# A mixture-of-experts and attention kernel: one weight split, two low cuts and four weight saves are put in other places

## The chip, the core and the metric

The kernel runs on one core of a Trainium2 chip. The metric is the time of one execution in microseconds, measured on the device. The engines of the core are TensorE (PE), VectorE (DVE), ScalarE (ACT), GpSimd (POOL) and SyncE (SP); each works through its own list of instructions in order, and they wait for each other on semaphores. SP computes nothing here: it issues DMAs.

## The reference

A block over 2048 tokens of 512 numbers: half an expert layer, a linear-recurrence attention, and half of the same expert layer again.

```python
x = x + 0.5 * _L0_ffn_ref(_layernorm(x), ...)    # 8 experts, top 2 of them for each token
x = x + _L0_attn_ref(_layernorm(x), ...)         # projections, convolution, scan over time, gate, projection
x = x + 0.5 * _L0_ffn_ref(_layernorm(x), ...)    # the same weights as the first
```

The expert layer scores each token against 8 experts, takes the best two with a softmax of their scores, and for each of them computes `silu(x @ w1 + b1) @ w2 + b2` with 352 hidden numbers. All inputs are float32.

## The kernel before

Products of float32 quality are made of float16 halves: every operand is split into a high half (the value rounded to float16) and a low half (what is left over), and PE adds three products. So each weight of an expert has to be split once before it is used. A split expert is a tile of 128 partitions by 2 x 2944 float16 numbers, 1472 KB.

The program has two expert layers (phase 0 and 1) with the attention between them. Phase 0 does the following.

The weights come in. SP loads the eight experts one by one into three staging buffers (`weights_in`), so expert e waits until expert e - 3 is split. Experts 0 and 1 are split by DVE (`split_low`). For experts 2 and 3, ACT makes the high half (`split_high`) and PE makes the low half in six column cuts each, twelve low pieces n = 0 to 11 (`low_piece`, L696 on PE): value minus high half into a PSUM bank, which ACT then empties with the second `low_piece` (L1087). The first eight pieces share four banks, so piece 4 waits until piece 0 is evacuated. For experts 4 to 7, ACT makes the high half and DVE the low half in six cuts each (`low_cut`, L1439, cuts n = 0 to 23). Expert 4's high half is one whole instruction ahead of the evacuations on ACT (L1407); those of experts 5 to 7 are made in halves inside the slot loop (`half_high`).

The routing. PE counts the tokens of each expert, DVE derives a position for every token and expert, and PE turns that order around with two groups of sixteen small products (L723, in `route`). On PE the low pieces stand between these: pieces 0 to 7, first sixteen products, pieces 8 and 9, last sixteen products, pieces 10 and 11. The last sixteen release DVE (L1512), which makes the list of slots; POOL's first gather needs that list.

The slot loop. The 39 slot tiles of 128 rows are gathered by POOL from DRAM into two buffers, and 4 tiles later their results are scattered. For tile t, PE transposes the rows (`xt`), ACT and DVE split them (`x_high`, `x_low`), PE multiplies up (`up`, which for tile t < 8 waits until expert t is split), DVE adds the bias, ACT applies silu, PE transposes again (`ht`), ACT and DVE split (`h_high`, `h_low`), PE multiplies down (`down`), DVE scales the output (`y_out`). The semaphore m_xt counts transposed tiles and starts at 2. The gather of tile t + 2 waits for the transpose of tile t, since both use one buffer. The first 8 tiles are written out; DVE's cuts of experts 4 to 7 stand in their gaps, four to a tile (`cut`). Then come 12 loop turns of two tiles, each with one piece of the attention weights at its end: SP loads it into one buffer, ACT makes the high half (L1149, signals a_hi), DVE the low half (L1577, signals a_lo).

The saves. Phase 1 needs the split weights again, but the attention uses their place. So SP stores every split expert to DRAM (`w_saved`) in `slot_weights` (L395): when all are split, eight turns of saving expert j, waiting for a_lo, and loading piece j, then four turns without a save. a_lo starts at 1, so the first two saves and the first piece don't wait for each other.

Of the kernel before, what the change touches and what calls it, by code (L numbers as in the profile page):

```python
# [27 lines left out]
E, HID = 8, 352  # L28
# [17 lines left out]
PIECES = (KD * NCOL + 2 * PAIRS * D) // BLOCK  # L46
OWN = 2
# [16 lines left out]
BYPE = 2  # L64
AHEAD = 8
CUTS = [(at, min(CH, FW - at)) for at in range(0, FW, CH)]
HALVES = ((0, 3 * CH), (3 * CH, FW))
LATER = OWN + BYPE
LOW_BANKS = (6, 7, 0, 1)
FIRST_BANKS = {2: 5, 3: 3}  # L70
BY_PE = (2, 5, 8, 11, 14)
# [30 lines left out]
def build(nc, x_in, ffn_w, gate_wT, gate_bias, b1, att_w, conv, rms_w, turns, out):  # L102
    ctx = ExitStack()
    with ctx:
# [13 lines left out]
        w_saved = dram("w_saved", (E, P, 2 * FW), F16)  # L118
# [67 lines left out]
        wexp, wexp2 = (w.rearrange("p (e w) -> p e w", e=E) for w in wflat)  # L186
# [116 lines left out]
        w_ready = sem("w_ready")  # L303
        w_diff = sem("w_diff")
        w_low = sem("w_low")
        w_save = sem("w_save")
        w_back = [sem(f"w_back{e}") for e in range(E)]
        a_in = sem("a_in")
        a_hi, a_lo = sem("a_hi"), sem("a_lo")
# [20 lines left out]
        m_xt, m_z, m_ht, m_y = (sem(n) for n in ("m_xt", "m_z", "m_ht", "m_y"))  # L330
# [44 lines left out]
        def _(sp):  # L375
# [6 lines left out]
            def weights_in(e):  # L382
                if OWN <= e - STAGES < LATER:
                    sp.wait_ge(w_low, len(CUTS) * (e - STAGES - OWN + 1))
                elif e >= STAGES:
                    sp.wait_ge(w_ready, e - STAGES + 1 - (BYPE if e - STAGES >= LATER else 0))
                if e == LATER + 2:
                    sp.wait_ge(m_xt, 3)
# [5 lines left out]

            def slot_weights():  # L395

                def turn(j, keep=False):
                    if keep:
                        sp.dma_start(w_saved[bass.ds(j, 1), :, :].rearrange("a p w -> p (a w)"),
                                     wexp[:, bass.ds(j, 1), :].rearrange("p a w -> p (a w)")).then_inc(w_save, 16)  # L400
                    sp.wait_ge(a_lo, j + 1)
                    sp.dma_start(apiece, att_w[bass.ds(j, 1), :, :].rearrange("a p w -> p (a w)")).then_inc(a_in, 16)

                sp.wait_ge(s_slotg, 1)
                sp.wait_ge(w_ready, E - BYPE)
                sp.wait_ge(w_low, len(CUTS) * BYPE)
                with sp.Fori(0, E) as j:
                    turn(j, True)
                with sp.Fori(E, PIECES) as j:
                    turn(j)  # L410

            def tiles_landed(k, n):
# [242 lines left out]
        def _(pe):  # L655
# [40 lines left out]
            def low_piece(e, i):  # L696

                n = len(CUTS) * (e - OWN) + i
                at, w = CUTS[i]
                b = LOW_BANKS[n % (4 if n < AHEAD else 2)]  # L700
                pe.wait_ge(w_hi, e - OWN + 1)
# [378 lines left out]
        def _(act):  # L1080
            ch = Chain(act, actc)

            def split_high(e):
                act.wait_ge(w_in[e % STAGES], 16 * (e // STAGES + 1))
                act.activation(wexp[:, e, 0:FW], wstage[:, e % STAGES], ACT.Copy, scale=WSCALE).then_inc(w_hi, 1)

            def low_piece(e, i):  # L1087
                n = len(CUTS) * (e - OWN) + i
                at, w = CUTS[i]
                b = LOW_BANKS[n % (4 if n < AHEAD else 2)]  # L1090
                act.wait_ge(w_diff, n + 1)
                act.activation(wexp[:, e, FW + at:FW + at + w], bank[b][:, 0:w], ACT.Copy, scale=WSCALE).then_inc(w_low, 1)
# [311 lines left out]
            act.wait_ge(s_dm, 1)  # L1404
            act.activation(th, dm, ACT.Tanh, scale=0.5).then_inc(s_tanh, 1)
            split_high(OWN + 1)
            split_high(LATER)  # L1407
            for e in range(OWN, LATER):
                for i in range(len(CUTS)):
                    low_piece(e, i)  # L1410
            slots(0)
            attention()
            attention_end()
# [6 lines left out]
        def _(v):  # L1420
# [18 lines left out]
            def low_cut(e, i):  # L1439
                at, w = CUTS[i]  # L1440
                v.wait_ge(w_hi, BYPE + 1 + (0 if e == LATER else 2 * (e - LATER) - (1 if at < HALVES[1][0] else 0)))
                last = v.scalar_tensor_tensor(wexp[:, e, FW + at:FW + at + w], wstage[:, e % STAGES, at:at + w], WSCALE,  # L1442
# [105 lines left out]
            def slots(ph):  # L1548
                o = SLOT_TILES * ph

                def x_low(t, par):
                    v.wait_ge(m_xh, o + t + 1)
                    v.tensor_tensor(xl[:, par], bank[par][:, :], xh[:, par], ALU.subtract).then_inc(m_xl, 1)  # L1553

                def add_bias(t, par):
                    ev = v.value_load(tile_exp[0:1, bass.ds(t, 1)], min_val=0, max_val=E - 1)
                    v.wait_ge(m_z, o + t + 3)
                    v.wait_ge(m_h, o + t + 1)
                    v.scalar_tensor_tensor(z[:, par], bank[2 + par][:, 0:HID], UNSCALE, b1_bc[:, bass.ds(ev * HID, HID)],  # L1559
                                           ALU.mult, ALU.add).then_inc(m_zb, 1)  # L1560

                def h_low(t, par):
                    v.wait_ge(m_hh, o + t + 1)
                    v.tensor_tensor(hl[:, par].rearrange("p a b -> p (a b)"), bank[4 + par][:, 0:KH * P],  # L1564
                                    hh[:, par].rearrange("p a b -> p (a b)"), ALU.subtract).then_inc(m_hl, 1)

                def y_out(t, j, par):
                    v.wait_ge(m_y, o + t + 3)

                    if not (ph == 0 and isinstance(j, int) and j == 0):  # L1570
                        v.wait_ge(y_st[par], 16 * ((SLOT_TILES // 2 + 1 - par) * ph + j))
                    v.tensor_scalar(yo[:, par], bank[6 + par][:, :], UNSCALE / GSCALE, slot_gate[:, bass.ds(t, 1)],  # L1572
                                    ALU.mult, ALU.mult).then_inc(m_yo, 1)

                def piece(q):
                    v.wait_ge(a_hi, q + 1)
                    v.scalar_tensor_tensor(att[:, bass.ds(q, 1), 1, :].rearrange("p a w -> p (a w)"), apiece, WSCALE,  # L1577
                                           att[:, bass.ds(q, 1), 0, :].rearrange("p a w -> p (a w)"), ALU.mult, ALU.subtract).then_inc(a_lo, 1)

                def cut(t, i):  # L1580
                    n = 4 * t + i
                    if not ph and isinstance(t, int) and n < (E - LATER) * len(CUTS):
                        low_cut(LATER + n // len(CUTS), n % len(CUTS))

                def step(t, j, par):
                    h_low(t, par)
                    cut(t, 0)
                    add_bias(t + 1, 1 - par)
                    cut(t, 1)
                    x_low(t + 2, par)  # L1590
                    cut(t, 2)
                    y_out(t, j, par)
                    cut(t, 3)

                for g in range(NCH):
                    v.wait_ge(g_out[g], 16 * (ph + 1))

                v.memset(hact[:, :, HID:HID + 1], 1.0)
                seq(v.memset(hact[:, :, HID + 1:KH * P], 0.0))
                v.wait_ge(b1_in[ph], 16)  # L1600
                v.wait_ge(h_xh, ph + 1)
                v.tensor_tensor(xl[:, 0, 0:D // 2], bank[0][:, 0:D // 2], xh[:, 0, 0:D // 2], ALU.subtract).then_inc(h_xl, 1)
                v.wait_ge(m_xh, o + 1)
                v.tensor_tensor(xl[:, 0, D // 2:D], bank[1][:, D // 2:D], xh[:, 0, D // 2:D], ALU.subtract).then_inc(m_xl, 1)
                marks(ph)
                add_bias(0, 0)
                x_low(1, 1)
                v.wait_ge(s_slotg, ph + 1)
                seq(v.tensor_copy(slot_gate[:, :], bank[5][:, KH * P:KH * P + SLOT_TILES]))
                for t in range(2 * PEELED):  # L1610
                    step(t, t // 2, t % 2)
                split = PEELED if ph else PEELED + PIECES
                if not ph:
                    with v.Fori(PEELED, split) as j:
                        step(2 * j, j, 0)
                        step(2 * j + 1, j, 1)
                        piece(j - PEELED)
                with v.Fori(split, SLOT_TILES // 2 - 1) as j:
                    step(2 * j, j, 0)
                    step(2 * j + 1, j, 1)  # L1620
                t = SLOT_TILES - 3
                step(t, t // 2, 0)
                h_low(t + 1, 1)
                add_bias(t + 2, 0)
                y_out(t + 1, t // 2, 1)
                h_low(t + 2, 0)
                if ph:
                    for n in BY_DVE[:HEAD_START]:
                        last_sum(n, 0)
                else:  # L1630
                    for i in range(3):
                        first_sum(i, 0)
                y_out(t + 2, t // 2 + 1, 0)
# [319 lines left out]
```

## Time and profile before

| | |
|---|---|
| median of 3 runs | 839.25 us (836.57 to 840.19) |
| the profiled execution | 839.29 us, its span 837.5 us |
| PE | 767.4 us busy, 92% of the span |
| DVE | 610.2 us busy, 73% |
| ACT | 357.4 us busy, 43% |
| POOL | 227.6 us busy, 27% |
| mean granted PE clock | 0.955 of full speed |
| DMA | 137.27 MB, mean 164 GB/s |

The profile is one execution. The span goes from the first to the last instruction. An engine is busy while it executes; waiting and issuing DMAs don't count. "Idle before <- releaser" names the instruction that ended a wait. A line such as L664 is a line of the kernel, and can be a helper's that many places use. Each byte count and landing time of a DMA is from its issue to its semaphore.

### The profile page before, as it was taken

The numbers are of one execution on the slowest core, as the hardware profiler recorded it, in microseconds if no ns is written. First come the engines' busy times: TensorE is split into PE (matmuls) and PEld (weight loads), VectorE is DVE, ScalarE is ACT, GpSimd is POOL, SyncE is SP. The second block draws the span as 40 slices with busy tenths as digits, with TensorE's granted clock in tenths as the row PEclk, the third lists the DMA queues.
The fourth block names the chain that finished last, engine by engine and source line by source line (L and its number), as shares of the span: only waits on it lengthen the run. The fifth ranks groups of instructions, "written<-read, shape, count | busy, mean of one in ns | idle before, by whom it ended". The sixth has DMA issues, their size and how long they took to land.

```text
span 837.5 us, 14085 instructions
## 1 busy us (share of the span) xinstructions
PE 767.4 (92%) x4204; PEld 424.4 (51%) x4205; DVE 610.2 (73%) x1037; ACT 357.4 (43%) x620; POOL 227.6 (27%) x226
## 2 busy tenths in 40 slices
PE   8679989999997998998899999999945999999997
PEld 5336556556563344444444444445524666666663
DVE  6957936666656469989989998898677555555557
ACT  5844424443433346544654654354161333333331
POOL 3203434545442001101111111103002444444431
PEclk9888989999999899799899999999986999999999
DMA  9955558885662801520261110254483573333698
GB/s 320 393 195 180 190 220 302 308 325 172 201 217 89 183 19 46 94 63 0 70 107 26 47 30 5 71 216 79 169 312 128 202 272 115 114 119 118 220 304 317
DMA packets 44955, 137.27 MB, mean 164 GB/s; under 512 B 5488, under 2 KB 5488, under 8 KB 41584
## 3 DMA queue, kind: packets, MB, share of 16 engines
q1 hardware_dynamic: 27536, 86.38, 28.7%
q0 software_dynamic: 17376, 50.34, 21.6%
q8 instruction: 24, 0.39, 0.2%
q14 instruction: 19, 0.16, 0.1%
HBM read 85.32 MB, written 51.38 MB: 163 GB/s over the span
## 4 chain that ended last, share of the span: by engine, by line
PE 73%; DVE 13%; DMA 6%; ACT 3%; issue 3%; POOL 1%; SPq 0%; DVEq 0%; ACTq 0%; POOLq 0%
PE bank L664 59%; PE bank L658 4%; DMA space<-xn_rows,slot_src 4%; PE bank L782 3%; PE bank L950 2%; DMA space<-ffn_w 1%; PE bank L866 1%; DVE space L1730 1%; PE bank L775 1%; DMA space<-x_in 1%; PE bank L704 1%; DVE space L1727 1%; DVE space L1436 1%; DVE bst L1430 1%; DVE space L1442 1%
## 5 line engine op out<-in xcount | busy, mean ns | idle before, releaser
L664 PE MATMUL bank<-space 128*128 (+2 forms) x2742 | 571.5, 361 | 7.8 <-ACT space L1204 2.1
L664 PEld LDWEIGHTS bank<-space 128*128 128x128 f16 (+1 forms) x2742 | 268.3, 99 | 254.6 <-issue 25.7
L589 POOL DMA_INDIRECT y_rows<-space,slot_dst x78 | 87.1, 1117 | 160.7 <-DVE space L1572 160.7
L585 POOL DMA_INDIRECT space<-xn_rows,slot_src x78 | 77.7, 996 | 121.9 <-PE bank L658 57.5
L1128 ACT ACTIVATE space<-bank 128x512 f16<-128x512 f32 x76 | 45.3, 597 | 132.9 <-PE bank L658 132.9
L1572 DVE TENSOR_SCALAR space<-bank,slot_gate 128x512 f32<-128x512 f32 x78 | 58.5, 751 | 59.4 <-PE bank L664 59.4
L1559 DVE SCALAR_TENSOR_TENSOR space<-bank,space 128x352 f32<-128x352 f32 x78 | 40.9, 524 | 58.5 <-PE bank L664 54.0
L1145 ACT ACTIVATE space<-bank 128x384 f16<-128x384 f32 x78 | 38.2, 490 | 89.4 <-PE bank L782 89.4
L1553 DVE TENSOR_TENSOR space<-bank,space 128x512 f16<-128x512 f32 x76 | 52.5, 691 | 29.7 <-ACT space L1128 29.6
L658 PE MATMUL bank<-ident,space 128*128 128x128 f32 x432 | 65.7, 283 | 5.3 <-DMA space<-xn_rows,slot_src 3.4
L1727 DVE SCALAR_TENSOR_TENSOR space<-space,cang 128x512 f32<-128x512 f32 x84 | 63.1, 751 | 5.8 <-ACT space L1225 3.6
L613 POOL TENSOR_TENSOR space<-space,power 128x8 f32<-128x8 f32 x12 | 23.8, 1986 | 142.4 <-ACT space L1253 142.4
L658 PEld LDWEIGHTS bank<-ident,space 128*128 128x128 f32 x432 | 53.7, 146 | 14.7 <-DMA space<-xn_rows,slot_src 4.5
L1225 ACT ACTIVATE space<-bank 128x512 f32<-128x512 f32 x48 | 28.5, 594 | 59.9 <-PE bank L664 59.9
L1730 DVE SCALAR_TENSOR_TENSOR space<-space,conv_sb 128x512 f32<-128x512 f32 x72 | 48.7, 746 | 0.0
L1564 DVE TENSOR_TENSOR space<-bank,space 128x384 f16<-128x384 f32 x78 | 43.2, 554 | 4.2 <-ACT space L1145 2.2
L1140 ACT ACTIVATE space<-space 128x352 f32<-128x352 f32 x78 | 38.2, 489 | 15.0 <-DVE space L1559 14.9
L782 PE MATMUL bank<-ident,space 128*128 128x128 f32 x234 | 39.8, 279 | 0.4 <-issue 0.2
L782 PEld LDWEIGHTS bank<-ident,space 128*128 128x128 f32 x234 | 28.9, 142 | 20.5 <-issue 9.9
L623 POOL DMA_DIRECT2D x_rows<-space x12 | 10.6, 882 | 100.6 <-ACT space L1276 100.6
L664 PE MATMUL bank<-space,gw 128*8 128x256 f32 x128 | 30.3, 379 | 0.6 <-ACT space L1120 0.6
L1430 DVE BATCH_NORM_STATS2 bst<-space 128x6 f32<-128x512 f32 x40 | 24.7, 680 | 2.0 <-DMA space<-x_in 2.0
(210 smaller groups left out, 769.7 us busy)
## 6 DMA issues: line engine op xcount, KB each, us to landing
space<-ffn_w SPq DMA_DIRECT2D x8, 1472.0 KB, 9.4
w_saved<-space SPq DMA_DIRECT2D x8, 1472.0 KB
space<-w_saved SPq DMA_DIRECT2D x8, 1472.0 KB, 9.1
xn_rows<-space SPq DMA_DIRECT2D x8, 1024.0 KB, 6.1
space<-y_rows SPq DMA_DIRECT2D x16, 512.0 KB, 5.9
space<-x_in SPq DMA_DIRECT2D x7, 1024.0 KB, 7.0
space<-att_w SPq DMA_DIRECT2D x12, 518.0 KB, 4.1
space<-y_rows POOLq DMA_DIRECT2D x6, 1024.0 KB, 9.1
```

The lines of the kernel that those rows point to most:

```text
L585: gp.indirect_dma_start(dst, None, rows, bass.IndirectOffsetOnAxis(ap=index, axis=0)).then_inc(done, 16)
L589: gp.indirect_dma_start(y_rows, bass.IndirectOffsetOnAxis(ap=slot_dst[:, t:t + 1], axis=0), yo[:, t % 2], None).then_inc(y_st[t % 2], 16)
L658: last = pe.transpose(dst[:, k * P:(k + 1) * P], src[:, k * P:(k + 1) * P], ident[:, :])
L664: last = pe.matmul(dst, a, b, start=(n == 0), stop=(n == len(terms) - 1))
L782: last = pe.transpose(bank[4 + par][:, c * P:(c + 1) * P], hact[:, par, c * P:(c + 1) * P], ident[:, :])
L1128: act.activation(xh[:, par], bank[par][:, :], ACT.Copy).then_inc(m_xh, 1)
L1553: v.tensor_tensor(xl[:, par], bank[par][:, :], xh[:, par], ALU.subtract).then_inc(m_xl, 1)
L1559: v.scalar_tensor_tensor(z[:, par], bank[2 + par][:, 0:HID], UNSCALE, b1_bc[:, bass.ds(ev * HID, HID)], ALU.mult, ALU.add).then_inc(m_zb, 1)
L1564: v.tensor_tensor(hl[:, par].rearrange("p a b -> p (a b)"), bank[4 + par][:, 0:KH * P], hh[:, par].rearrange("p a b -> p (a b)"), ALU.subt ...
L1572: v.tensor_scalar(yo[:, par], bank[6 + par][:, :], UNSCALE / GSCALE, slot_gate[:, bass.ds(t, 1)], ALU.mult, ALU.mult).then_inc(m_yo, 1)
L1727: seq(v.scalar_tensor_tensor(a, raw[:, p, kind, j:j + CH], cang[:, p, kind, j:j + 1], a, ALU.mult, ALU.add))
L1730: return ch(v.scalar_tensor_tensor(vcon[:, par, eo], raw[:, p, 2 + eo, j:j + CH], conv_sb[:, p, 2 + eo, j:j + 1], vcon[:, par, eo], ALU.mu ...
```

## The change

There are three parts.

On ACT, the high half of expert 4 (`split_high(LATER)`) stands behind the twelve evacuations instead of ahead of them.

On DVE, two low cuts stand ahead of the slot loop, one behind the bias of tile 0 and one behind the split of tile 1; all later cuts move forward by two places, so that the last is made in tile 5 after the bias instead of after the output.

On SP, experts 0 to 3 are saved as soon as they are split and tiles 3, 4, 5 and 6 are transposed (m_xt 6 to 9), ahead of the wait for the gates and for the other experts. Experts 4 to 7 are saved in the first four loop turns, and in a turn the wait for a_lo now comes first, then the save, then the piece.

```diff
--- before.py
+++ after.py
@@ -66,6 +66,7 @@
 CUTS = [(at, min(CH, FW - at)) for at in range(0, FW, CH)]
 HALVES = ((0, 3 * CH), (3 * CH, FW))
 LATER = OWN + BYPE
+SOON = 4
 LOW_BANKS = (6, 7, 0, 1)
 FIRST_BANKS = {2: 5, 3: 3}
 BY_PE = (2, 5, 8, 11, 14)
@@ -394,19 +395,26 @@
 
             def slot_weights():
 
+                def save(j):
+                    sp.dma_start(w_saved[bass.ds(j, 1), :, :].rearrange("a p w -> p (a w)"),
+                                 wexp[:, bass.ds(j, 1), :].rearrange("p a w -> p (a w)")).then_inc(w_save, 16)
+
                 def turn(j, keep=False):
+                    sp.wait_ge(a_lo, j + 1)
                     if keep:
-                        sp.dma_start(w_saved[bass.ds(j, 1), :, :].rearrange("a p w -> p (a w)"),
-                                     wexp[:, bass.ds(j, 1), :].rearrange("p a w -> p (a w)")).then_inc(w_save, 16)
-                    sp.wait_ge(a_lo, j + 1)
+                        save(j + SOON)
                     sp.dma_start(apiece, att_w[bass.ds(j, 1), :, :].rearrange("a p w -> p (a w)")).then_inc(a_in, 16)
 
+                sp.wait_ge(w_ready, OWN)
+                sp.wait_ge(w_low, len(CUTS) * BYPE)
+                for j in range(SOON):
+                    sp.wait_ge(m_xt, 6 + j)
+                    save(j)
                 sp.wait_ge(s_slotg, 1)
                 sp.wait_ge(w_ready, E - BYPE)
-                sp.wait_ge(w_low, len(CUTS) * BYPE)
-                with sp.Fori(0, E) as j:
+                with sp.Fori(0, E - SOON) as j:
                     turn(j, True)
-                with sp.Fori(E, PIECES) as j:
+                with sp.Fori(E - SOON, PIECES) as j:
                     turn(j)
 
             def tiles_landed(k, n):
@@ -1404,10 +1412,10 @@
             act.wait_ge(s_dm, 1)
             act.activation(th, dm, ACT.Tanh, scale=0.5).then_inc(s_tanh, 1)
             split_high(OWN + 1)
-            split_high(LATER)
             for e in range(OWN, LATER):
                 for i in range(len(CUTS)):
                     low_piece(e, i)
+            split_high(LATER)
             slots(0)
             attention()
             attention_end()
@@ -1578,7 +1586,7 @@
                                            att[:, bass.ds(q, 1), 0, :].rearrange("p a w -> p (a w)"), ALU.mult, ALU.subtract).then_inc(a_lo, 1)
 
                 def cut(t, i):
-                    n = 4 * t + i
+                    n = 4 * t + i + 2
                     if not ph and isinstance(t, int) and n < (E - LATER) * len(CUTS):
                         low_cut(LATER + n // len(CUTS), n % len(CUTS))
 
@@ -1604,7 +1612,9 @@
                 v.tensor_tensor(xl[:, 0, D // 2:D], bank[1][:, D // 2:D], xh[:, 0, D // 2:D], ALU.subtract).then_inc(m_xl, 1)
                 marks(ph)
                 add_bias(0, 0)
+                cut(-1, 2)
                 x_low(1, 1)
+                cut(-1, 3)
                 v.wait_ge(s_slotg, ph + 1)
                 seq(v.tensor_copy(slot_gate[:, :], bank[5][:, KH * P:KH * P + SLOT_TILES]))
                 for t in range(2 * PEELED):
```

## Rows read from the trace of the kernel before

**Rows 1.** Chain that ended last, shares of the span by engine, from the page.
```profile
PE 73%; DVE 13%; DMA 6%; ACT 3%; issue 3%; POOL 1%; SPq 0%; DVEq 0%; ACTq 0%; POOLq 0%
```
**Rows 2.** Timeline of ACT: start us, us, engine, line, operation, [idle before <- releaser].
```profile
46.79 2.66 ACT L1085 ACTIVATE space<-space 128x2944 f16<-128x2944 f32 x1 [6.10 <-DMA space<-ffn_w]
...
61.06 0.49 ACT L1092 ACTIVATE space<-bank 128x384 f16<-128x384 f32 x1 [0.21 <-PE bank L705]
64.99 0.38 ACT L1133 ACTIVATE space<-bank 128x256 f16<-128x256 f32 x1 [3.44 <-PE bank L746]
...
134.32 1.05 ACT L1149 ACTIVATE space<-space 128x1036 f32 x1
```
**Rows 3.** Timeline of PE around the route, same columns.
```profile
45.25 1.02 PE L704 MATMUL bank<-space,ident 128*128 128x512 f32 x2
...
50.07 2.05 PE L704 MATMUL bank<-space,ident 128*128 128x512 f32 x2 [3.59 <-ACT space L1092]
...
53.70 1.02 PE L704 MATMUL bank<-space,ident 128*128 128x512 f32 x2
...
58.49 0.56 PE L723 MATMUL bank<-space 128*128 128x39 f16 x16
```
**Rows 4.** Timeline of DVE, route, first slot tiles and one attention piece.
```profile
50.28 0.81 DVE L1506 TENSOR_TENSOR space<-space,toks 128x624 f16<-128x624 f16 x1
...
59.09 0.20 DVE L1512 TENSOR_SCALAR space<-bank 128x39 f32<-128x39 f32 x1 [7.89 <-PE bank L723]
...
71.68 0.69 DVE L1553 TENSOR_TENSOR space<-bank,space 128x512 f16<-128x512 f32 x1 [1.05 <-ACT space L1128]
...
73.25 0.68 DVE L1442 SCALAR_TENSOR_TENSOR space<-space 128x512 f16<-128x512 f32 x1
...
136.00 1.23 DVE L1577 SCALAR_TENSOR_TENSOR space<-space 128x1036 f32 x1
```
**Rows 5.** Timeline of PE in the first slot tiles.
```profile
78.94 0.60 PE L658 MATMUL bank<-ident,space 128*128 128x128 f32 x4
...
101.84 1.96 PE L664 MATMUL bank<-space 128*128 x12 [1.37 <-DVE space L1442]
...
110.84 1.95 PE L664 MATMUL bank<-space 128*128 x12
115.66 1.12 PE L658 MATMUL bank<-ident,space 128*128 128x128 f32 x4 [2.86 <-DMA space<-xn_rows,slot_src]
116.56 4.05 PE L664 MATMUL bank<-space 128*128 x9
...
121.04 2.29 PE L664 MATMUL bank<-space 128*128 x12
```
**Rows 6.** Chain in order of time, near tile 10: start us, us, what.
```profile
104.51 11.10 DMA space<-xn_rows,slot_src
```
**Rows 7.** Timeline of SP: the DMAs that it issues.
```profile
80.36 0.34 SPq L389 DMA_DIRECT2D space<-ffn_w  x1
...
102.11 0.37 SPq L399 DMA_DIRECT2D w_saved<-space  x1
102.76 0.37 SPq L402 DMA_DIRECT2D space<-att_w  x1
103.69 0.68 SPq L399 DMA_DIRECT2D w_saved<-space  x1
127.91 0.35 SPq L402 DMA_DIRECT2D space<-att_w  x1
```
**Rows 8.** Busy us by engine in 112 to 114 us, then PE clock, DMA share, GB/s.
```profile
112.00:114.00 2.00, 0.80 (x6) 0.29 (x3) 0.70 (x2) 0.00 (x0) 0.73 (x1) 1.00 0.99 408
```
**Rows 9.** DMA issues at 102 to 104 and 127 to 129: KB each, us to landing.
```profile
w_saved<-space SPq DMA_DIRECT2D x2, 1472.0 KB
space<-att_w SPq DMA_DIRECT2D x1, 518.0 KB, 7.5
...
space<-att_w SPq DMA_DIRECT2D x1, 518.0 KB, 4.2
```

## Prediction

> **What bounds the kernel now.** I read the chain of waits first [rows 1]: TensorE (PE) holds 73% of it, so a microsecond counts only where PE itself stands still or a wait of PE ends sooner. Three such places lie in front of or inside the first slot loop, and the change touches all three.
>
> First, the routing. ScalarE (ACT) waits 6.10 us for the DMA of expert 4 and then scales its high half for 2.66 us [rows 2]. Behind that instruction stand, on ACT, the twelve evacuations of the low pieces. PE has filled its four banks by about 46.3 and stands still for 3.59 us until ACT empties one [rows 3]. The products that turn the order of the tokens around stand behind those pieces on PE; the last sixteen start at 58.49 [rows 3], and VectorE (DVE) waits 7.89 us for them, though its own part was done at about 51.1 [rows 4]. Gathers, gates and slot loop hang on that wait.
>
> Second, the up product of slot tile 7 waits 1.37 us for the last low cut of expert 7 on DVE [rows 5].
>
> Third, the transposes of slot tile 10 wait for a gather that took 11.10 us [rows 5, 6]. SP had just issued a save of a whole expert, a piece of the attention weights and a second save within 1.6 us [rows 7], and the DMA engines were full, 408 GB/s at a share of 0.99 [rows 8]. PE is idle 2.86 us and then runs nine products in 4.05 us, which is the lower of its two clock levels (1.2 GHz, not 2.4); in the rows before, two steps take 9.00 us, that is 4.5 each, and this one takes 121.04 - 110.84 = 10.2 us [rows 5]. It costs 5.7 us.
>
> **The change part by part.**
>
> *Expert 4's high half behind the low pieces: -5.3 us.* The first four pieces leave PE as now, the last one starting at 45.25 [rows 3]. ACT empties them as they come, so piece 4 starts one piece later, at about 46.35. From 53.70 to 58.49 lie four pieces and sixteen small products: 4.79 us at full clock, some 1.1 us a piece [rows 3]. Pieces 4 and 5 (the second is narrower) now take 50.07 to 53.70 because they start at the low clock; without the idle time I give them 2.1 us. The last sixteen products then start at 46.35 + 2.1 + 4.79 = 53.2 instead of 58.49: 5.3 us earlier. DVE's part is ready at 51.1 [rows 4], so PE still decides, with 2 us to spare. The moved instruction itself is hidden: ACT is idle for 3.44 us between its last piece and the first slot tile, waiting for a transpose behind the first gather [rows 2], and 2.66 fits in with 0.8 us left. Without that cover it would cost up to 2.66. Expert 5's load waits for the sixth evacuated piece, so it moves forward as well.
>
> *Two cuts ahead of the slot loop: -1.4 us.* Every cut moves forward by two places, and the last one leaves its place after the output of tile 5 for one after that tile's bias, about half a step earlier. The 1.37 us go [rows 5]; what PE waits for next there is the split of x, already done. The first added cut lies in 1.05 us of DVE's idle time; a cut takes 0.68 [rows 4]. The second delays the first h split by some 0.4 us, and PE still has an up product and four transposes to do before it needs that. Cost: nothing.
>
> *Four saves during the first tiles: -5.7 us and +2.5 us.* The burst of two saves disappears; beside the piece that loads attention weights only save 4 is issued, and save 5 waits for the first piece to be used. But saves 0 to 3 now wait for the same transposes as the gathers of tiles 5 to 8, so each save is issued just ahead of a gather. The gather that took 11.10 us landed when everything issued ahead of it had drained [rows 6, 7], so I count in order of issue. A piece behind one save landed after 7.5 us [rows 9]: 1.51 MB and 0.53 MB at 408 GB/s are 5.0 us, and 2.5 us are fixed. A gather (0.26 MB) behind one save and one scatter would therefore take some 7.5 us. It has two steps, 9.0 us, so a save alone would do no harm. Expert 7's load, however, goes out at about 78.3 (two cut places ahead of the 80.36 of now [rows 7]), just ahead of save 0, which follows the transpose that starts at 78.94 [rows 5]. That adds 3.7 us of bytes less 1.3 us of lead: the gather of tile 5 takes 9.9 and comes 0.9 late. From then on each step brings a save, a gather and a scatter, 2.03 MB or 5.0 us, against 4.5: another 0.5 for each of tiles 6, 7 and 8. Sum 2.4, say 2.5 us. Bounds: 0, if gathers pass the saves, and 6, if the engines move only 0.36 MB per us; nothing here can be a gain beyond the 5.7.
>
> *The order of save and piece in the loop: +3.5 us.* This is the part that I hold against the change. Now the piece is issued as soon as the one before is used, at 127.91, and the save after it; it lands in 4.2 us [rows 7, 9]. After the change the save stands first in SP's queue, and the piece follows 0.65 us later (as 102.11 and 102.76 show [rows 7]) and behind its bytes. The only piece that was so placed landed after 7.5 us [rows 9]. For the next one that gives 127.91 + 0.65 + 7.5 = 136.06, while ACT takes it up at 134.32 [rows 2]: 1.74 us late. ACT's copy takes 1.05 us, so DVE's copy starts at about 137.15 instead of 136.00 [rows 4]. The h split stands behind it on DVE, PE's down product behind that: 1.15 us for each loop turn, and the next piece is issued that much later too, so no slack is won back. Saves 5, 6 and 7 travel with pieces 1, 2 and 3: three turns, 3.5 us. Piece 0 has over 20 us. Bounds: 0 with the 4.2 us of today, and 7.4 if a gather and a scatter (1.3 us) get in front of it as well. I take the middle, since the 7.5 is a measurement of the same order of issue.
>
> The last four turns lose their saves; PE did not wait for them, so nothing is gained.
>
> **Sum.** The profiled execution took 839.29 us, as good as the median of 839.25. 839.3 - 5.3 - 1.4 - 5.7 + 2.5 + 3.5 = 832.9 us.
>
> **The rivals.**
> *Gathers pass the saves.* If the engines served the queues of POOL and SP in turn, the 2.5 us fall away: 830.4. For it speaks that most gathers in later turns come in time although a save is under way; against it that one gather of 11.10 us. The Trainium skill (DMA: Bandwidth & Descriptors, Queues, rings and completion order) states this very rule: each DMA engine goes round the queues that have work, packet by packet. By that the 11.10 us gather should not have waited for two saves; the row disagrees, so I give it little. Chance 0.13.
> *The piece comes in time.* If it lands within 5.7 us behind the save, the 3.5 us fall away: 829.4. Only the row of 7.5 us speaks against it. Chance 0.12.
> *Starved tiles at half clock, slower than before.* If each of the four gathers behind a save comes so late that the clock falls as at 116.56, each tile costs 5.7 instead of 0.6: 839.3 - 5.3 - 1.4 - 5.7 + 22.8 + 3.5 = 853.2. Two such tiles already give 842.9; from there on the change loses. It decides from a wait of nearly 3 us; the 1.37 us wait did not bring the clock down, since the next steps took 4.5 us [rows 5]. Chance 0.07.
> *The early start does not arrive.* If the moved 2.66 us delay the first slot tile, or the first gather stays behind expert 5's load, most of the 5.3 is lost: about 838. Chance 0.08.
> The forecast has 0.60.
>
> **How the numbers follow.** The forecast's own bounds are 0 to 6 and 0 to 7.4 for the two costs, so 826.9 to 840.3; both ends at once are unlikely, and I take 827.5 to 838.5. Something like 0.5% (4.2 us) is what a measurement can tell from no change. Faster than 835.05: most of the forecast and the first two rivals, 0.74. Within: 0.20. Slower: 0.06, two or more starved tiles.
>
> **What would show it.** PE's idle time at 46 us and ACT's wait for expert 4 gone, ACT's third whole high half between the last piece and the first x split, and DVE's 7.89 us wait down to about 2.6. No wait of PE for the last cut. Gathers of tiles 5 to 8 on the chain, each followed by under 1.5 us of idle PE, and none of 11 us. Three loop turns in which ACT waits for the DMA of the attention weights, pieces landing in 7 to 8 us. I am wrong if PE's clock falls in tiles 4 to 9, if those three waits are missing, or if the first gather isn't some 5 us earlier.

## The result, and the profile after

The changed kernel takes 835.10 us (median of 20 runs, 833.36 to 838.49) beside 839.12 us of the kernel before on the same chips (20 runs, 834.15 to 841.21). The ratio is 0.9966, with a 95% interval of 0.9953 to 0.9979: faster, by 4.0 us by the medians and 2.9 us by the ratio. The forecast was 832.9 us, 6.4 us faster. The time lies inside the range of 827.5 to 838.5, but the gain is 0.63 of the forecast by the medians and 0.45 by the ratio. The profiled execution took 834.6 us, its span 832.8 against 837.5. Of all the runs below one is left out of its kernel's ratio: with the piece ahead of the save, one execution took 1331 us at a mean granted clock of 0.556, the other five 828 to 831 us.

The chain on the page of the changed kernel, by engine and by line:

```profile
PE 72%; DVE 13%; DMA 6%; ACT 4%; issue 2%; POOL 1%; SPq 0%; DVEq 0%; ACTq 0%; POOLq 0%
PE bank L672 58%; PE bank L666 4%; PE bank L790 3%; DMA space<-att_w 3%; DMA space<-xn_rows,slot_src 2%; PE bank L958 2%; PE bank L874 1%; DVE space L1737 1%; PE bank L712 1%; DVE space L1740 1%; DMA space<-x_in 1%; PE bank L783 1%; DVE space L1444 1%; PE bank L892 1%; DVE bst L1438 1%
```

Two entries answer to what was moved: the loads of the attention weights now stand on the chain with 3%, and the gathers have fallen from 4% to 2%. The timeline of PE, in the columns of [rows 3, 5]:

```profile
53.65 0.56 PE L731 MATMUL bank<-space 128*128 128x39 f16 x16
...
74.10 0.60 PE L666 MATMUL bank<-ident,space 128*128 128x128 f32 x4
...
85.36 0.66 PE L666 MATMUL bank<-ident,space 128*128 128x128 f32 x4 [1.05 <-DMA space<-xn_rows,slot_src]
...
90.52 0.66 PE L666 MATMUL bank<-ident,space 128*128 128x128 f32 x4 [0.45 <-DMA space<-xn_rows,slot_src]
...
96.29 0.66 PE L666 MATMUL bank<-ident,space 128*128 128x128 f32 x4 [1.05 <-DMA space<-xn_rows,slot_src]
...
99.05 1.95 PE L672 MATMUL bank<-space 128*128 x12
...
108.44 1.95 PE L672 MATMUL bank<-space 128*128 x12
...
112.93 1.95 PE L672 MATMUL bank<-space 128*128 x12
...
131.18 2.11 PE L672 MATMUL bank<-space 128*128 x9 [1.85 <-DVE space L1572]
...
142.22 2.11 PE L672 MATMUL bank<-space 128*128 x9 [1.52 <-DVE space L1572]
...
153.27 2.11 PE L672 MATMUL bank<-space 128*128 x9 [1.55 <-DVE space L1572]
```

The first line is the last group of sixteen products of the route, at 53.65 instead of 58.49 [rows 3]. The transposes of tile 3 (74.10) stand against 78.94 [rows 5]: 4.84 us ahead. The up product of tile 7 (99.05 against 101.84) is only 2.79 ahead, although its own wait of 1.37 us is gone; so 3.4 us were lost between. At tile 9 (108.44 against 110.84) it is 2.40, and 3.8 us are lost in all. At tile 10 (112.93 against 121.04) it is 8.11: the stall of 5.7 us is gone. Then come the three waits for DVE in the loop, 1.85, 1.52 and 1.55 us. From the transposes of tile 3 on, the low clock of [rows 5] is nowhere in these rows: the granted clock is 1.00 from 68 to 160 us.

DVE waits for the route 2.13 us, no longer 7.89 [rows 4], and ACT makes expert 4's high half between its last evacuation and the first slot tile, then waits once for each of the three pieces; a third wait like the two last lines follows at 150:

```profile
54.25 0.20 DVE L1520 TENSOR_SCALAR space<-bank 128x39 f32<-128x39 f32 x1 [2.13 <-PE bank L731]
```

```profile
56.22 0.49 ACT L1100 ACTIVATE space<-bank 128x384 f16<-128x384 f32 x1 [0.21 <-PE bank L713]
56.61 2.65 ACT L1093 ACTIVATE space<-space 128x2944 f16<-128x2944 f32 x1
59.91 0.38 ACT L1141 ACTIVATE space<-bank 128x256 f16<-128x256 f32 x1 [0.65 <-PE bank L754]
...
127.99 1.07 ACT L1157 ACTIVATE space<-space 128x1036 f32 x1 [1.60 <-DMA space<-att_w]
...
139.03 1.07 ACT L1157 ACTIVATE space<-space 128x1036 f32 x1 [1.16 <-DMA space<-att_w]
```

What those waits are shows in the chain in order of time (start us, us, what):

```profile
74.97 10.35 DMA space<-xn_rows,slot_src
...
86.29 9.96 DMA space<-xn_rows,slot_src
...
120.13 7.73 DMA space<-att_w
...
131.38 7.52 DMA space<-att_w
...
142.42 7.53 DMA space<-att_w
```

The gathers of tiles 5 and 7 take 10.35 and 9.96 us, and the three pieces 7.5 to 7.7. SP's timeline shows expert 7's load and the first save 1.36 us apart, and the DMA engines are full from 82 to 104 us; the second fence is busy us by engine in 90 to 92 us, then PE clock, DMA share and GB/s, the third the DMA issues at 119 to 120.5 us with KB and us to landing:

```profile
73.42 0.34 SPq L390 DMA_DIRECT2D space<-ffn_w  x1
...
74.78 0.34 SPq L399 DMA_DIRECT2D w_saved<-space  x1
```

```profile
90.00:92.00 2.00, 1.55 (x10) 0.98 (x10) 1.55 (x4) 0.79 (x2) 0.62 (x2) 1.00 1.06 443
```

```profile
w_saved<-space SPq DMA_DIRECT2D x1, 1472.0 KB, 6.2
space<-att_w SPq DMA_DIRECT2D x1, 518.0 KB, 7.7
```

### The profile page after: what moved, and what is told of

It is laid out like the page before. It is cut to its first block, busy times and chain, and to the rows that moved or that the text cites. A ratio compares the mean times of both kernels' runs of the same rounds, so it can differ in the third digit from the quotient of the medians.

```text
span 832.8 us, 14074 instructions
## 1 busy us (share of the span) xinstructions
PE 762.7 (92%) x4204; PEld 423.4 (51%) x4205; DVE 609.7 (73%) x1037; ACT 357.9 (43%) x620; POOL 227.6 (27%) x226
## 4 chain that ended last, share of the span: by engine, by line
PE 72%; DVE 13%; DMA 6%; ACT 4%; issue 2%; POOL 1%; SPq 0%; DVEq 0%; ACTq 0%; POOLq 0%
PE bank L672 58%; PE bank L666 4%; PE bank L790 3%; DMA space<-att_w 3%; DMA space<-xn_rows,slot_src 2%; PE bank L958 2%; PE bank L874 1%; DVE space L1737 1%; PE bank L712 1%; DVE space L1740 1%; DMA space<-x_in 1%; PE bank L783 1%; DVE space L1444 1%; PE bank L892 1%; DVE bst L1438 1%
## 5 line engine op out<-in xcount | busy, mean ns | idle before, releaser
L597 POOL DMA_INDIRECT y_rows<-space,slot_dst x78 | 84.9, 1088 | 162.6 <-DVE space L1580 162.6
L593 POOL DMA_INDIRECT space<-xn_rows,slot_src x78 | 79.6, 1020 | 114.8 <-PE bank L666 57.1
```

Source lines behind the costliest of these rows:

```text
L593: gp.indirect_dma_start(dst, None, rows, bass.IndirectOffsetOnAxis(ap=index, axis=0)).then_inc(done, 16)
L597: gp.indirect_dma_start(y_rows, bass.IndirectOffsetOnAxis(ap=slot_dst[:, t:t + 1], axis=0), yo[:, t % 2], None).then_inc(y_st[t % 2], 16)
```

## The experiments

All times are medians beside the kernel before on the same chip. The ratios are not the quotients of these medians, so differences read from them come out slightly otherwise; where that matters, both are named. An L number belongs to the kernel of the run that is shown.

**The piece ahead of the save (changed kernel).**

```diff
                 def turn(j, keep=False):
                     sp.wait_ge(a_lo, j + 1)
+                    sp.dma_start(apiece, att_w[...]).then_inc(a_in, 16)
                     if keep:
                         save(j + SOON)
-                    sp.dma_start(apiece, att_w[...]).then_inc(a_in, 16)
```

> The changed kernel, but in a loop turn the piece of the attention weights is issued ahead of the save. Theory (the DMA engines serve SP's queue in the order of issue): the pieces of turns 1 to 3 land after some 4.2 us as in the kernel before, instead of 7.5 to 7.7; ACT doesn't wait for them; the turns take 9.5 us instead of 11.0; the time falls by 4.7 us against the changed kernel, to about 830.4 us. Rival (the engines are full, and the bytes of a save slow the turn wherever it stands): the turns stay near 11 us and the time near 835 us.

Measured: 830.09 us, ratio 0.9907 (0.9871 to 0.9944), 5.0 us less than the changed kernel. The pieces land in 4.3 us again, and PE's waits in the three turns are gone. The DMA issues at 116.5 to 120.5 us of this kernel:

```profile
w_saved<-space SPq DMA_DIRECT2D x1, 1472.0 KB
space<-att_w SPq DMA_DIRECT2D x1, 518.0 KB, 4.3
```

The theory holds: with the same bytes in the other order the three turns cost nothing.

**The first two parts with the saves of before.** The function `slot_weights` is that of the kernel before; the rest is the changed kernel.

> The changed kernel with the first two parts (expert 4's high half, the two cuts) and the saves as in the kernel before. Theory: the stall of tile 10 comes back (6.0 us by the profile), the four small stalls of tiles 4 to 8 (3.8 us) and the three late pieces (4.7 us) go: 2.5 us less than the changed kernel, about 832.6 us; so the third part as a whole loses. Rival (the third part gains, as was forecast): 837 us or more. A second rival: the stall of tile 10 costs its full 6 us only in some executions, as the kernel before has runs between 834 and 841 us; then the runs of this kernel spread likewise, over 4 us or more.

Measured: 827.08 us, ratio 0.9880 (0.9847 to 0.9912). That is 5.5 us less than the theory gave, and 8.0 us less than the changed kernel (7.2 by the ratios): the third part as a whole loses 7 to 8 us on top of the other two. The stall of tile 10 did come back, but small. PE, SP and POOL in this kernel:

```profile
106.56 0.66 PE L659 MATMUL bank<-ident,space 128*128 128x128 f32 x4 [1.41 <-DMA space<-xn_rows,slot_src]
107.05 2.11 PE L665 MATMUL bank<-space 128*128 x9
```

```profile
93.02 0.36 SPq L400 DMA_DIRECT2D w_saved<-space  x1
93.67 0.37 SPq L403 DMA_DIRECT2D space<-att_w  x1
94.60 0.81 SPq L400 DMA_DIRECT2D w_saved<-space  x1
```

```profile
96.57 0.97 POOL L586 DMA_INDIRECT space<-xn_rows,slot_src  x1 [1.07 <-PE bank L659]
```

PE waits 1.41 us, not 2.86, and the nine products behind take 2.11 us, not 4.05 [rows 5]. The first save goes out 3.55 us ahead of the gather of tile 10 (93.02 and 96.57); in the kernel before it was 2.40 us (102.11 [rows 7] and 104.51 [rows 6]), since the last cut held up the saves. So the cuts had taken most of that stall away (the run with the cuts alone, below, shows it without the first part). The runs spread over 4.3 us (824.45 to 828.71), so the second rival is not excluded by this run alone.

**Saves behind the gathers.**

```diff
                 for j in range(SOON):
-                    sp.wait_ge(m_xt, 6 + j)
+                    sp.wait_ge(m_y, 4 + j)
                     save(j)
```

> The changed kernel, but saves 0 to 3 wait for the down product of tiles 1 to 4 (m_y 4 to 7) instead of the transpose of tiles 3 to 6, which comes just ahead of it; so the gathers of tiles 5 to 8 are issued ahead of their save. Theory (order of issue decides): those gathers no longer have their own save in front of them, and of the 3.8 us of stalls under 1.5 us are left: 832 to 833 us. Rival (the queues are served in turn, or the full engines alone make the stall): the gathers take 10 us as now, and the time stays at 835 us.

Measured: 834.53 us, ratio 0.9953 (0.9933 to 0.9973): no difference from the changed kernel that can be measured, which is the rival's time and not the theory's 832 to 833. In its profile PE's waits for gathers fall from 2.6 to 1.0 us, but the steps of tiles 5 to 7, from transposes to transposes, still take 5.1 to 5.5 us, and the gathers are slow all the same; from the chain in order of time:

```profile
84.89 9.30 DMA space<-xn_rows,slot_src
...
95.16 8.99 DMA space<-xn_rows,slot_src
```

So it is not the one save right ahead of a gather: the order of issue within a step is worth no time that can be measured, and the theory fell. How the engines shared the two queues is told below, with the rivals.

**A save every second tile.**

```diff
-                    sp.wait_ge(m_xt, 6 + j)
+                    sp.wait_ge(m_xt, 6 + 2 * j)
```

> The changed kernel, but saves 0 to 3 wait for the transposes of tiles 3, 5, 7 and 9 (m_xt 6, 8, 10, 12). Theory (what comes in per step, 2.03 MB, is more than the engines move in a step; with a save every second tile it is less): gather 5 still comes about 1 us late behind expert 7's load and save 0, the others in time; of 3.8 us some 1.3 are left, 832 to 833 us. Rival (a save just ahead of a gather makes it late, whatever is behind it): about half of the stalls stay and the time is 834 us.

Measured: 834.61 us, ratio 0.9963 (0.9943 to 0.9983): again no difference, and not the theory's 832 to 833. The gathers of tiles 6 to 9 did come in time, but the last two saves now go out right ahead of piece 0, and ACT waits for that one too:

```profile
117.26 1.07 ACT L1157 ACTIVATE space<-space 128x1036 f32 x1 [3.00 <-DMA space<-att_w]
```

PE's wait behind it is 2.65 us, so a fourth late piece took what the tiles gave back. The same with the piece ahead of the save separates the two:

> The changed kernel with the piece ahead of the save and with saves 0 to 3 at tiles 3, 5, 7 and 9. Theory (the engines move 2.03 MB in some 5 us, a step takes 4.5): with a save every second tile only the gather of tile 5, behind expert 7's load and save 0, is late; of the stalls in tiles 4 to 8 about half goes against the kernel with the piece first: 828 us. Rival (a save ahead of a gather costs the same however far apart): 830 us.

Measured: 828.09 us, ratio 0.9875 (0.9851 to 0.9899), 2.0 us less than with the piece first alone (2.7 by the ratios; the two intervals overlap), on the theory's side. Only the wait of tile 5 is left of any size, behind expert 7's load and save 0:

```profile
85.25 0.66 PE L666 MATMUL bank<-ident,space 128*128 128x128 f32 x4 [1.24 <-DMA space<-xn_rows,slot_src]
```

**Early saves in halves.** The kernel with the piece first; saves 0 to 3 are cut into high and low halves, and the turns follow by one:

```diff
                 for j in range(SOON):
                     sp.wait_ge(m_xt, 6 + j)
-                    save(j)
+                    save(j, 0, FW)
                 ...
+                turn(0)
+                for j in range(SOON):
+                    sp.wait_ge(m_xt, 11 + j)
+                    save(j, FW, 2 * FW)
```

> The changed kernel with the piece ahead of the save, and saves 0 to 3 cut in two: the high halves at tiles 3 to 6, the low halves at tiles 8 to 11, behind piece 0; experts 4 to 7 are saved in turns 1 to 4. Theory (bytes per step decide): 0.75 MB of a save and 0.52 MB of gather and scatter in a step stay under what the engines move, the gather of tile 5 takes some 8 us of its 9, and the stalls of tiles 4 to 8 go: 826 us. Rival (any save issued together with a gather makes it late): 829 us or more.

Measured: 826.71 us, ratio 0.9859 (0.9834 to 0.9884), 3.4 us less than with whole saves in the same tiles (4.0 by the ratios). No wait of PE for a gather is left in the slot loop. So a save beside a gather does not always make it late. This run changes two things, though: the bytes of a step, and the packets of a save, which are now 5888 bytes instead of 11776; which of them counts it doesn't separate. The run before this one keeps the packets and thins out the saves, and gains as well.

**Each part alone, on the kernel before.** First the high half of expert 4 behind the low pieces:

> The kernel before with the first part alone: expert 4's high half behind the low pieces. Theory: the last sixteen products of the route come 5.3 to 5.8 us earlier, and nothing behind them takes it back: 833 us. Rival (the stalls behind it swallow the gain): 837 us or more.

Measured: 830.49 us, ratio 0.9907 (0.9886 to 0.9928): 8.7 us less (7.8 by the ratio), more than either theory. From PE's first low piece to the last sixteen products it takes 12.6 us instead of 17.6. The rest shows at tile 10:

```profile
111.70 0.66 PE L658 MATMUL bank<-ident,space 128*128 128x128 f32 x4 [2.88 <-DMA space<-xn_rows,slot_src]
112.19 2.11 PE L664 MATMUL bank<-space 128*128 x9
```

The wait for the gather is there with 2.88 us, but the clock does not fall: the nine products take 2.11 us. The up product of tile 10 follows that of tile 9 after 7.6 us instead of 10.2, so of the 5.7 us 2.6 are gone without any change to saves or gathers. The second part alone, the two cuts:

> The kernel before with the second part alone: the two cuts ahead of the slot loop. Theory after the run with the saves as before: the last cut sends the saves off earlier against the gather of tile 10 (3.5 us ahead of it, not 2.4), so that gather is only 1.4 us late, the clock stays up, and of the 6.0 us stall 4.4 go with the 1.4 us of the cut: 5.8 us less, 833 us. Rival (the parts add up as in the forecast, the cuts bring their own 1.4 us alone): 837.3 us.

Measured: 834.59 us, ratio 0.9949 (0.9933 to 0.9966): 4.6 us less. The wait of tile 10 is half as long, as the theory said:

```profile
115.73 0.66 PE L658 MATMUL bank<-ident,space 128*128 128x128 f32 x4 [1.45 <-DMA space<-xn_rows,slot_src]
116.22 2.11 PE L664 MATMUL bank<-space 128*128 x9
```

The third part alone:

> The kernel before with the third part alone: the four early saves and the save ahead of the piece. Theory: 6.0 us of the burst go, 3 to 3.8 us of stalls in tiles 4 to 8 and 4.7 us of late pieces come: 2 us slower than before, about 841 us. Rival (by the prices of the forecast, 5.7 against 2.5 and 3.5): 0.3 us slower, 839 us.

Measured: 842.89 us, ratio 1.0066 (1.0042 to 1.0091): 3.7 us slower (5.5 by the ratio), the theory's side. Tile 10 doesn't wait in its profile, so alone the early saves do remove that stall. Tile 6 waits 1.86 us for its gather, and the first of three turns for its piece (by way of DVE):

```profile
97.22 0.66 PE L666 MATMUL bank<-ident,space 128*128 128x128 f32 x4 [1.86 <-DMA space<-xn_rows,slot_src]
...
138.27 2.11 PE L672 MATMUL bank<-space 128*128 x9 [1.90 <-DVE space L1572]
```

**The kernel before, profiled again.**

> The kernel before, unchanged, for a second profile. Theory: the wait of nearly 3 us for the gather of tile 10 is there again, but the fall of the clock behind it need not be: where it is missing, step 10 loses 3 us instead of 5.7, and the run takes 835 or 836 us, which is the lower of the two groups of times that this kernel shows. Rival: the fall of the clock belongs to that wait, and the profile shows the same 5.7 us.

The run took 839.11 us, and the clock fell again:

```profile
115.98 1.12 PE L658 MATMUL bank<-ident,space 128*128 128x128 f32 x4 [2.92 <-DMA space<-xn_rows,slot_src]
116.89 4.05 PE L664 MATMUL bank<-space 128*128 x9
```

So both profiles of this kernel have the fall, and its faster runs, down to 834 us, were not caught in a profile. Their mean granted clock speaks for it that they lack the fall: in the runs beside the experiments it is 0.957 to 0.961 in all nine below 837 us, and 0.952 to 0.955 in all above 838.7. Where in the run the difference lies is not shown.

**Each save behind the piece of its own turn (first two parts).**

```diff
-                    if keep:
-                        sp.dma_start(w_saved[...], wexp[...]).then_inc(w_save, 16)
                     sp.wait_ge(a_lo, j + 1)
                     sp.dma_start(apiece, att_w[...]).then_inc(a_in, 16)
+                    if keep:
+                        sp.dma_start(w_saved[...], wexp[...]).then_inc(w_save, 16)
```

> The first two parts, and the eight saves of the kernel before each issued behind the piece of its own turn, where the kernel before issues save 0 ahead of piece 0 and save 1 right behind it. Theory (a gather waits for what was issued ahead of it): only one save and one piece lie ahead of the gather of tile 10, which then comes in time; the 1.4 us that were left of that stall go, and no piece is late: 825.5 us. Rival (two saves were never the cause, the gather is late behind any save): 827 us as with the saves of before.

Measured: 828.34 us, ratio 0.9875 (0.9856 to 0.9895), so nothing gained over the saves of before; the theory's 825.5 fell. Yet tile 10 no longer waits: its transposes follow 4.49 us behind those of tile 9. The eight turns with a save take 9.7 us instead of 9.5 and give it back, with small waits of PE that the profile puts down to nothing it shows:

```profile
128.74 0.54 PE L783 MATMUL bank<-ident,space 128*128 128x128 f32 x3 [0.28 <-issue]
```

Why these turns are slower stays open.

## Why the prediction was right or wrong

**Expert 4's high half: -5.3 us, right in mechanism, too small.** Every foretold sign is there: PE's idle time, ACT's wait and most of DVE's are gone, and the moved instruction is hidden with 0.65 us to spare (0.8 forecast). From the first low piece (40.86 before, 41.79 after) to the last sixteen products it took 17.63 us and takes 11.86, so the term is 5.8 us; that the profile shows 4.84 is a start 0.93 us later in this execution.

**Two cuts: -1.4 us, right for what it named, incomplete.** The wait of 1.37 us is gone and nothing took its place. What the step missed is that the last cut also held up the saves. With them leaving 1.2 us earlier against the gather, the wait of tile 10 halves: alone, the cuts bring 4.6 us.

**Four saves: -5.7 and +2.5 us; the cost was too small.** The gather of tile 5 was put at 9.9 us and took 10.35, and it was late by 1.05 us (0.9 forecast). But the tiles 4 to 8 lost 3.8 us by the differences above. PE's waits for the gathers of tiles 5, 6 and 7 make 1.05 + 0.45 + 1.05 = 2.55 us of that, which is the term as it was put, though not spread as it was put: 0.5 us for each of tiles 6 to 8 was forecast, and tile 7's step alone took 1.3 us too long. The other 1.3 us stand in the same steps without a late gather in front of them; with the saves in halves they are gone but for some tenths at tile 4, so they too come with the saves. The forecast counted the bytes of the scatters, but not that an output waits for them: DVE does so twice, at the outputs of tiles 4 and 5. Whether PE lost the 1.3 us by that wait is not shown.

```profile
93.82 0.75 DVE L1580 TENSOR_SCALAR space<-bank,slot_gate 128x512 f32<-128x512 f32 x1 [0.69 <-DMA y_rows<-space,slot_dst]
...
99.01 0.75 DVE L1580 TENSOR_SCALAR space<-bank,slot_gate 128x512 f32<-128x512 f32 x1 [0.71 <-DMA y_rows<-space,slot_dst]
```

And the 5.7 us are for the most part no merit of the early saves in this kernel. They were read from the kernel before; with the first two parts in place only 1.4 us of wait were left of them, and with the split alone the low clock was gone. The sum against the kernel before still holds, since the stall is counted once, but the third part's balance of +0.3 us is wrong: it measured +3.7 alone and +8.0 on top of the other two (5.5 and 7.2 by the ratios).

**Save ahead of piece: +3.5 us, right in place and cause, too small.** Three turns, three waits of ACT, pieces at 7.5 to 7.7 us where 7.5 was forecast. PE lost 1.85, 1.52 and 1.55 us instead of 1.15 each: the handovers were counted too short. In the chain of the first of these turns ACT starts 0.13 us behind the landing (127.86, 127.99) and DVE 0.25 us behind ACT's end (129.06, 129.31), where the forecast had 0.04 us for both. With pieces that land after 7.73, 7.52 and 7.53 us instead of 7.5 this gives 1.72, 1.51 and 1.52 us a turn. By run the order costs 5.0 us (4.6 if each median is set against its own kernel before). DVE's copy in the first of these turns:

```profile
129.31 1.24 DVE L1585 SCALAR_TENSOR_TENSOR space<-space 128x1036 f32 x1 [1.69 <-ACT space L1157]
```

So the steps that failed are the two costs, "say 2.5 us" and "three turns, 3.5 us". They measured 3.8 and 4.9 us, 2.7 too much together, which is about what is missing (6.4 forecast, 4.0 by the medians, 2.9 by the ratio). The first part's 0.5 us in excess and what the executions differ by make up the rest. Behind the first cost stands a reading that the packets do not bear out: that a gather lands when what was issued ahead of it has drained (next paragraph).

**The rivals.** That gathers pass the saves and cost nothing fell: they took some 10 us with a save right ahead, and 9 us without one. But the rule that the forecast counted by, in order of issue, fell with it. The trace keeps every packet of the DMAs. POOL's queue (q0, 4096 bytes a packet) and SP's (q1, 11776 in a save) show, with packets and MB, first while the gather of tile 5 moves in the changed kernel (81.4 to 84.2 us), then in the kernel before, 4 to 6 us behind the issue of tile 10's gather (108.3 to 110.6):

```profile
q1 hardware_dynamic: 79, 0.93, 78.3%
q0 software_dynamic: 79, 0.26, 22.7%
```

```profile
q1 hardware_dynamic: 165, 0.96, 103.8%
q0 software_dynamic: 2, 0.00, 0.0%
```

In the first stretch the engines take the queues in turn, a packet of each (16 of q0's 79 are the small ones that end a DMA): followed engine by engine from 79 to 104 us, where that can be told, a data packet of one queue has one of the other behind it 791 times, and one of its own 164 times. The Trainium skill (DMA: Bandwidth & Descriptors, Queues, rings and completion order) has each engine take turns between its queues packet by packet; these rows agree. Taking turns doesn't make a gather quick here, since every 4096 bytes wait for 11776 of a save: from 82 to 104 us POOL's queue moved 2.30 of 9.22 MB, and at that rate the 0.52 MB of a step's gather and scatter take 5.0 us (an estimate from these numbers) against a step of 4.5. A whole save for 128 packets of POOL is the same 2.03 MB, so the forecast's count by order of issue came near 10.35 us in part by luck. The second stretch shows what taking turns does not explain: the gather issued at 104.51 has its first packet at 110.65, where one issued at 98.47, ahead of the saves, has it at 100.14. Why a gather begins so late while SP's queue moves stays open.

That the piece comes in time fell too. Starved tiles at half clock did not occur; the longest wait in those tiles was 1.05 us. The early start arrived whole.

## What to carry to other kernels

Price each part of a change in the kernel that already has the other parts: here a stall of 5.7 us was credited to one part while another had removed most of it, and the best versions tried leave the costly order out (826.71 to 828.34 us for four that cannot be told apart, against 835.10). On one queue, where the piece moved only behind the save ahead of it, issue the small transfer that someone waits for ahead of the bulk one: the same bytes in the other order cost 5.0 us. Free DMA time on average is no room for a burst: compare the bytes of one step with what the engines move in a step (2.03 MB in 4.5 us was too much, 1.27 MB in half as large packets was not). And look at the packets: with two queues served in turn, the one with the small packets gets the small share of the bytes.

## What was not expected of the hardware

A wait of the same length brought the clock down in one kernel and not in another: after 2.86 and 2.92 us of idle PE it fell to the lower level, after 2.88 us it stayed up. The Trainium skill (TensorE: Matmul & The Clock Gate, Part 1: The HAM clock gate) says that the chip's view of PE's activity runs free of the kernel, so that the point of a change varies; these three rows are in line with it. Such a fall costs here some 3 us: from the transposes of tile 10 to those of tile 11 it takes 7.51 us with it (the kernel before) and 4.55 us without (the split alone).
